# Value sums of the attention groups asked in two visits per group

**Profile.** One profiled execution on the slowest core, in us unless ns is written; L12 is line 12 of the kernel. 1 busy time (PEld: TensorE's weight loads), 2 busy tenths in 40 slices (PEclk: granted clock), 3 DMA queues, 4 the chain that ended last, 5 costly groups with the idle time before them and its releaser, 6 DMA issues.

```text
span 945.5 us, 17730 instructions
## 1 busy us (share of the span) xinstructions
PE 802.0 (85%) x7045; PEld 406.0 (43%) x7045; DVE 674.6 (71%) x1534; ACT 547.7 (58%) x797; POOL 330.8 (35%) x395
## 2 busy tenths in 40 slices
PE   2799999998998888999998788878978878999565
PEld 0355555555554545556555223323323232343224
DVE  4877777775556558888888758877888735545696
ACT  3255655565666655544555257657758577668444
POOL 2434334441244562200000134434444440531654
PEclk9999999999999989999999569989999899999857
DMA  9000000001000000000000000000000000000001
GB/s 284 38 2 2 1 1 2 2 1 52 1 2 2 1 1 2 1 1 2 1 2 1 1 1 2 1 1 1 1 1 2 1 1 1 0 0 1 0 1 45
DMA packets 3905, 10.97 MB, mean 12 GB/s; under 512 B 1110, under 2 KB 1622, under 8 KB 3491
## 3 DMA queue, kind: packets, MB, share of 16 engines
q1 hardware_dynamic: 3824, 9.83, 3.1%
HBM read 8.78 MB, written 1.05 MB: 10 GB/s over the span
## 4 chain that ended last, share of the span: by engine, by line
PE 56%; DVE 22%; ACT 10%; issue 5%; POOL 5%; DMA 1%; SPq 0%; POOLq 0%; DVEq 0%; ACTq 0%
PE sum_bank L1638 14%; DVE Mneg L1117 8%; PE pair_bank L1412 8%; PE ring_bank L1412 8%; PE ring_bank L1557 8%; PE sum_bank L1412 4%; PE pair_bank L1589 3%; POOL ex L546 2%; ACT probs L747 2%; DVE stats L979 2%; PE ring_bank L1647 2%; ACT O L698 2%; POOL probs L611 1%; PE ring_bank L1572 1%; PE pair_bank L1816 1%
## 5 line engine op out<-in xcount | busy, mean ns | idle before, releaser
L1117 DVE TENSOR_REDUCE Mneg<-ring_bank 128x1 f16<-128x512 f32 (+3 forms) x576 | 305.0, 574 | 76.3 <-PE ring_bank L1557 42.7
L747 ACT ACTIVATE probs<-pair_bank 128x1024 f32<-128x1024 f32 (+2 forms) x256 | 240.6, 969 | 88.8 <-PE pair_bank L1593 33.4
L603 POOL TENSOR_TENSOR diag<-probs,seen 128x256 f32<-128x256 f32 x128 | 93.4, 730 | 136.1 <-ACT probs L747 135.8
L561 POOL TENSOR_TENSOR probs<-Kf,c 128x2048 f16<-128x2048 f16 (+1 forms) x32 | 68.8, 2151 | 168.5 <-DVE Kf L1107 108.9
L1557 PE MATMUL ring_bank<-Kf,Qr 32*128 32x512 f16 x256 | 80.9, 420 | 32.7 <-DVE Mneg L1117 22.9
L1557 PE MATMUL ring_bank<-probs,Qr 128*128 128x77 f16 (+4 forms) x512 | 95.6, 253 | 15.0 <-DVE Mneg L1117 9.3
L1638 PE MATMUL sum_bank<-probs,Vone 128*9 128x128 f32 (+4 forms) x1024 | 93.5, 449 | 2.9 <-ACT probs L747 2.2
L538 POOL TENSOR_TENSOR rstd<-rstd,half 128x4 f32<-128x4 f32 x24 | 24.3, 1012 | 184.3 <-DVE rstd L991 184.3
L805 ACT ACTIVATE probs<-pair_bank 128x512 f32<-128x512 f32 x72 | 42.6, 593 | 59.2 <-PE pair_bank L1412 59.2
L1589 PE MATMUL pair_bank<-Qf,probs 128*128 128x512 f16 (+4 forms) x320 | 74.0, 319 | 0.5 <-ACT probs L747 0.5
L1557 PEld LDWEIGHTS ring_bank<-probs,Qr 128*128 128x128 f16 x512 | 45.5, 98 | 56.3 <-issue 21.2
(11 more groups left out here) (265 smaller groups left out, 1654.7 us busy)
## 6 DMA issues: line engine op xcount, KB each, us to landing
stage<-w_split_dram SPq DMA_DIRECT2D x1, 2304.0 KB, 14.8
w<-w_down_dram SPq DMA_DIRECT2D x1, 1152.0 KB, 5.2
x<-x_in_dram SPq DMA_DIRECT2D x4, 256.0 KB, 4.2
out_dram<-x SPq DMA_DIRECT2D x4, 256.0 KB, 2.1
c<-k_dram SPq DMA_DIRECT2D x1, 641.0 KB, 5.8
diag<-pen_in_dram SPq DMA_DIRECT2D x1, 616.0 KB
w<-penT_in_dram SPq DMA_DIRECT2D x1, 616.0 KB
we<-w_slots_dram SPq DMA_DIRECT2D x1, 576.0 KB, 15.5
```

The source lines that it names most:

```text
L561: nc.gpsimd.tensor_tensor(alone[:, n % NG, :, 0:kw], Kf[:, n % NG, 0:kw].unsqueeze(1).to_broadcast([P, GH, kw]), c16[:, K_HEAD:K_HEAD + GH ...
L603: nc.gpsimd.tensor_tensor(diag[:, u], probs[:, u].rearrange("p (r c) -> p r c", r=2)[:, :, k * P:(k + 1) * P], seen[:].unsqueeze(1).to_bro ...
L747: nc.scalar.activation(probs[:parts, (i * units + u) % slots].rearrange("p (a b) -> p a b", a=2)[:, :, 0:width], pair[:, :, 0:width], ACT. ...
L1117: last_part = nc.vector.tensor_reduce(Mneg[:, i % 2, t:t + tiles, 32 * g + M_ROW], bank[:, c:c + tiles * w].rearrange("p (t k) -> p t k", ...
```

**Timings so far.**

| | before |
|---|---|
| median of 3 runs | 944.87 us (944.65 to 949.94) |
| profiled execution | 947.38 us, span 945.5 us |
| TensorE matmul busy | 802.0 us, 85% |
| VectorE busy | 674.6 us, 71% |
| ScalarE busy | 547.7 us, 58% |
| GpSimd busy | 330.8 us, 35% |
| mean granted clock of TensorE | 0.94 |

**Reference program.**

```python
# alibi layer (16 heads of 8)
scores = einsum('bhqd,bhkd->bhqk', q, k) / sqrt(D) + bias
scores = where(causal, scores, -inf)
probs = softmax(scores, axis=-1)
out = einsum('bhqk,bhkd->bhqd', probs, v)
...
# late layer: softmax over all keys, the later keys zeroed afterwards
alpha = softmax(scores, axis=-1)
alpha = where(causal, alpha, 0)
Y = einsum('bhqk,bkhd->bqhd', alpha, V)
```

**Change tried.** The stages asked in a step come from a table. The order of the stages and the products in them stay.

| kind | before | after |
|---|---|---|
| alibi | stage 0 in step 1, 1 in step 3, 2 in step 0 of the next group | 0 and 1 in step 3, 2 in step 0 of the next |
| late | 0 in step 1, 1 in step 2, 2 in step 3, 3 in step 0 of the next | 0 and 1 in step 2, 2 and 3 in step 0 of the next |
| cross | 0 in step 0 of the next | the same |

```diff
-def stages_of(kind, j):
-
-    a = sum(EXP_CHUNK[kind][:j])
-    z = a + EXP_CHUNK[kind][j]
-    return range(a // 2, z // 2)
+VISITS = {"alibi": ((2,), (), (), (0, 1)), "cross": ((0,), (), (), ()), "late": ((2, 3), (), (0, 1), ())}
...
                     if j == 0:
                         of = n - 1
-                        for s in stages_of(group_of(of)[0], 3):
+                        for s in VISITS[group_of(of)[0]][0]:
                             sum_values(of, s)
...
                     of = n if j else n - 1
-                    done = [] if first and j == 0 else stages_of(group_of(of)[0], (j - 1) % 4)
+                    done = [] if first and j == 0 else VISITS[group_of(of)[0]][j]
                     for s in done:
                         sum_values(of, s)
...
-                            for s in stages_of("cross", 3):
+                            for s in VISITS["cross"][0]:
                                 sum_values(LATE - 1, s)
...
-            for s in stages_of("late", 3):
+            for s in VISITS["late"][0]:
                 sum_values(3 * GROUPS - 1, s)
```

**Predicted.** It took TensorE as the limit in the first kind of attention, and TensorE and VectorE, coupled by three ring banks, in late groups. Terms -3 - 6 - 5 + 10 = -4 gave 942 us, range 930 to 957.

**After the run.** Change in run time: +4.6%.

| | before | after |
|---|---|---|
| median | 945.09 us (944.65 to 949.94, 4 runs) | 998.25 us (986.66 to 1003.67, 4 runs) |
| span of the profiled execution | 945.5 us | 1001.9 us |
| mean granted clock | 0.94 | 0.899 |

The kernel is slower: ratio 1.0463, 95% interval 1.038 to 1.0546.

The account below looks back on a forecast made before the run.

Parts of the forecast that it names:

- 14 us of savings: Alibi and late groups: 3 and 6 us from visits removed, 5 us from waits partly filled by a visit's earlier half.
- 10 us for a starved VectorE: Late groups: VectorE idling longer after merged visits, less what freed steps return, taken as 10 us from 6 to 14.
- A visit was said to cost 0.2 us beyond its products: Every visit: 0.10 us before it starts and 0.10 within it; 16 removed in alibi, 32 in late, 3 and 6 us.
- The earlier half of a double visit was to fill the wait: Merged visits: waits for the last exponential and GpSimd's masked product partly filled, some 0.3 us a group, 5 us in all.
- make VectorE idle 1.1 us longer: Late groups: a 2.3 us visit adds some 1.1 us to VectorE's 0.21 us idle time, twice a group.
- give back 0.4 to 0.9 us each: Late groups: each of two steps losing its visit returns 0.4 to 0.9 us before VectorE's own work bounds it.
- The net of these two points: Late groups: VectorE's longer idling less the time returned by freed steps, put at 0.4 to 0.9 us a group.
- No wait of ScalarE on the sums was to get longer: ScalarE: no longer wait, since a group's sums still end before the next group's exponentials reuse their slots.
- The strongest way to a slower time: Late groups: idle TensorE's clock falls and VectorE starves, 1 us a group, 16 us, 960 us; slower by over 1%: 0.24.

**Why the prediction was wrong.**

The prediction was 942 us, no change, in a range of 930 to 957. The measured median is 998.25 us, with the kernel at 1.0463 times the one before.

The main cause of the slower time: in the late groups TensorE and VectorE overlap less, and TensorE's clock falls more often. Merging the visits (the places in a group's four steps where TensorE is asked for value sums) puts 2.28 us of value sums without score rows in one step and leaves the next step without sums. In the first VectorE waits for TensorE, in the second TensorE waits for VectorE. With the late groups alone changed the kernel took 994.03 us (1.0493 times) and with the alibi groups alone 947.48 us (0.9993 times), so the late groups carry all of it. Their stretch grew from 215.1 to 258.5 us. Both parts of that can be sized:

- At the full clock. In six pairs of like groups that had it (granted clock 0.99 or 1.00) the time rose by 1.1 to 1.5 us, 1.38 on average (13.02 to 14.54 us, for one); over the 13 groups that still compute score rows that is an estimated 18 us.
- The clock. Its mean in the stretch fell from 0.95 to 0.83, the same 1986 matmuls keep TensorE busy for 199.4 us in place of 177.0, and a like group takes 18.98 us at 0.73 against 14.63 at 1.00. The remaining 25 us are put down to it. When the emptied steps were filled with 336 repeated matmuls, the clock rose to 0.92 and 14.7 us of these came back, with the group at the full clock unchanged. That is shown; that the other 10 us are the clock too is inferred.

The prediction's sum was 14 us of savings against 10 us for a starved VectorE. None of its totals held: the savings were about nothing, the starving cost an estimated 18 us, and the clock, which the sum put at nothing and named only as a way to a slower time, cost some 25. That last is the largest failed step. Point by point:

- A visit was said to cost 0.2 us beyond its products, to be gained in both kinds, 3 us and 6 us. Nothing of it reached the time. In alibi the merged visits left the kernel where it was. In late groups the chain of waits has 2.28 us for two stages where two visits had 1.20 each: 0.12 us, and in a path that grew elsewhere.
- The earlier half of a double visit was to fill the wait for the last exponential and the masked product, 5 us. Not so: the chain comes to the late visit through the query rows that ScalarE copies and the ring of three banks for score rows, and not through the exponentials, as before the change. Only the weight loads of the visit wait for an exponential, 0.42 us before and 0.42 after. The earlier half of the visit had no wait to fill.
- A double visit was to make VectorE idle 1.1 us longer, twice a group. Right: 0.21 became 1.29 us, and 1.02 became 2.10.
- The two steps that lose their visit were to give back 0.4 to 0.9 us each. This step failed too. They gave back 0.21 and 0.23. VectorE can only regain what it had been idle there, which the timeline before showed: 0.21 us in one and 0.65 (0.49 + 0.16) in the other. With the measured terms a group loses 1.08 x 2 - 0.44 = 1.7 us of VectorE's time, against 1.52 us measured; VectorE is also busy for 0.19 us less in it (10.70 against 10.89).
- The net of these two points was given as 0.4 to 0.9 us a group, 6 to 14 us. From its own terms it is 2.2 less 0.8 to 1.8, so 0.4 to 1.4 us a group and 6 to 22 us. The slip hid a part of the risk, but even with 22 us the sum gives 953 us, inside the range; without a term for the clock the sum could not reach the measured time.
- No wait of ScalarE on the sums was to get longer. One did: its copy of the finished sums, which had no wait in the group before, waits 2.52 us for the double visit at the start of the like group and 0.93 us at its end. The chain of waits doesn't pass through it, so it is not shown to cost anything.
- The strongest way to a slower time was that TensorE idles in the steps without a visit and its clock falls, together with the starved VectorE. It had both mechanisms, and its 960 us for them was too little by far: 1 us a group where the starving took 1.4 and the clock some 25 us in all. Its chance was the 0.24 of a slower kernel. In the late groups before, the clock fell to 0.91 or less only in the three with a layer norm, where TensorE waits 3.2 us for VectorE once, and the prediction gave shorter waits no price.

Three visits a late group, one double and one emptied step, took 970.48 us (1.0227 times) and a group 13.79 us: half of the change costs half. With a single score unit (the rows of one ring bank) computed between the halves of the double visit the kernel took 977.84 us, and a group 14.22 us against 14.54: at the full clock the unbroken length matters less than how unevenly the sums lie over the steps.

**What to carry to other kernels.**

Where two engines feed each other through a few buffers, spread the work that feeds neither evenly: here the part of a piece that the buffered work didn't cover became idle time of the other engine in full (1.08 us more sums, 1.08 us more idle), and a step that lost its piece gave back only idle time that the other engine had in it. Read that idle time before crediting a step with it. The overhead saved by merging, here 0.12 us a pair, is small beside it. And count short, regular waits of TensorE as a risk to its clock, not only long ones: here it fell with none above 0.61 us in the group before.

**What was not expected of the hardware.**

TensorE's clock fell without any long idle time before it. In the run with the late groups alone changed, these are TensorE's waits in the step before the fall, by the timeline, and sums that ran slowed:

```profile
669.34 0.39 PE L1553 MATMUL ring_bank<-Kf,Qr 32*128 32x512 f16 x1 [0.57 <-DVE Mneg L1113]
...
669.94 0.39 PE L1553 MATMUL ring_bank<-Kf,Qr 32*128 32x512 f16 x1 [0.21 <-DVE Mneg L1113]
670.63 0.63 PE L1643 MATMUL ring_bank<-id,sums 128*128 128x128 f32 x4 [0.30 <-DVE Mneg L1113]
...
673.21 1.52 PE L1634 MATMUL sum_bank<-probs,Vone 128*9 128x384 f32 x8
```

No wait is longer than 0.57 us, nor is one longer than 0.61 us in the whole group before, which ran at a clock of 1.00, and yet the products that start at 673.21 take 1.52 us where the same ones take 0.83 at the full clock. The whole double visit takes 3.97 us. The Trainium skill, page "TensorE: Matmul & The Clock Gate", section "What's actually happening", says of this clock that "the default state is throttled, and activity releases the throttle". The run with 336 more matmuls agrees: more activity in the emptied steps, and a clock of 0.92 in place of 0.83. Why the lighter filling, each score matmul for the maxima issued twice, moved it only to 0.86 stays open, and so does which of a step's waits decides.
